# The 160 rows of an expert as 128 + 32 instead of 80 + 80

## The diff under test

The two parts of an expert's rows are 128 and 32 rows. The tiles get 128 partitions; the row fetch becomes two transfers, counted 32 instead of 16; the transposes, the scaling, the two small copies and the accumulating transfers go by parts of n rows. In the parts of DVE, one instruction for both halves becomes one for each part.

```diff
@@ -38,6 +38,7 @@
 FCH = FFN // P
 SLOTS = EXPERTS * CAP
 HALF = CAP // 2
+TAIL = CAP - P
 SPARE = CAP
 ZROWS = 76
 ROW = DIM + EXPERTS + 1
@@ -214,14 +215,14 @@
         g3 = pTf[:, 0:2 * FCH * BANK].rearrange("p (a j c) -> p a j c", a=2, j=FCH)
 
         EWT = sb("EWT", [P, STEP, EW])
-        er = sb("er", [HALF, STEP, 2, ROW])
-        tok4 = sb("tok4", [HALF, STEP, 2])
-        gate4 = sb("gate4", [HALF, STEP, 2])
+        er = sb("er", [P, STEP, 2, ROW])
+        tok4 = sb("tok4", [P, STEP, 2])
+        gate4 = sb("gate4", [P, STEP, 2])
         xeT = sb("xeT", [P, 2, CAP])
         sil4 = sb("sil4", [P, 2, FCH * CAP])
         g4 = sb("g4", [P, 2, FCH * CAP])
         yT = sb("yT", [P, 2, CAP])
-        yr = sb("yr", [HALF, STEP, 2, DIM])
+        yr = sb("yr", [P, STEP, 2, DIM])
 
         ps = es.enter_context(nc.psum_tensor("ps", [P, 8, BANK], F32))
 
@@ -383,8 +384,8 @@
                 sp.dma_start(EWT[:, i, :], ew[e]).then_inc(w_in[i], 16)
 
             def load_rows(e, i):
-                sp.dma_start(er[:, i, :, :], slots[bass.ds(e * CAP, CAP), :].rearrange("(h p) c -> p h c", h=2))\
-                    .then_inc(r_in[i], 16)
+                sp.dma_start(er[:, i, 0, :], slots[bass.ds(e * CAP, P), :]).then_inc(r_in[i], 16)
+                sp.dma_start(er[0:TAIL, i, 1, :], slots[bass.ds(e * CAP + P, TAIL), :]).then_inc(r_in[i], 16)
 
             for i in range(STEP):
                 load_expert(i, i, False)
@@ -490,11 +491,11 @@
                     pool.wait_ge(e_add[i % 2], 32 * (2 * k + i // 2))
 
                 wait_apart(pool, s_blank, e_y, e + 1)
-                for h in range(2):
+                for h, n in enumerate((P, TAIL)):
                     acc = out if i % 2 == 0 else acc1
                     pool.indirect_dma_start(
-                        acc, bass.IndirectOffsetOnAxis(ap=tok4[:, i, h:h + 1].bitcast(I32), axis=0),
-                        yr[:, i, h, :], None, bounds_check=last_row, oob_is_err=True,
+                        acc, bass.IndirectOffsetOnAxis(ap=tok4[0:n, i, h:h + 1].bitcast(I32), axis=0),
+                        yr[0:n, i, h, :], None, bounds_check=last_row, oob_is_err=True,
                         compute_op=ALU.add).then_inc(e_add[i % 2], 16)
 
 
@@ -723,11 +724,11 @@
                         last.then_inc(e_h, 1)
                 if lo <= -1 <= hi:
                     i1 = (i + 1) % STEP
-                    pe.wait_ge(r_in[i1], 16 * (k + 1 + (i + 1) // STEP))
+                    pe.wait_ge(r_in[i1], 32 * (k + 1 + (i + 1) // STEP))
                     if not (isinstance(e, int) and e < 0):
                         pe.wait_ge(e_xT, e + 1)
-                    for h in range(2):
-                        last = tr(ps[:, 0, h * HALF:(h + 1) * HALF], er[:, i1, h, 0:DIM], ident[0:HALF, 0:HALF])
+                    for h, n in enumerate((P, TAIL)):
+                        last = tr(ps[:, 0, h * P:h * P + n], er[0:n, i1, h, 0:DIM], ident[0:n, 0:n])
                     last.then_inc(e_xTp, 1)
                 if lo <= 1 <= hi:
                     pe.wait_ge(e_g, e)
@@ -744,8 +745,8 @@
                     pe.wait_ge(e_yT, e - 1)
                     if not (isinstance(e, int) and e < 3):
                         pe.wait_ge(e_y, e - 2)
-                    for h in range(2):
-                        last = tr(ps[0:HALF, 6, h * P:(h + 1) * P], yT[:, p, h * HALF:(h + 1) * HALF], ident)
+                    for h, n in enumerate((P, TAIL)):
+                        last = tr(ps[0:n, 6, h * P:(h + 1) * P], yT[:, p, h * P:h * P + n], ident)
                     last.then_inc(e_yp, 1)
 
             def ups(c):
@@ -1166,17 +1167,19 @@
                     i2 = (i + 2) % STEP
                     dve.wait_ge(e_yp, e - 1)
                     dve.wait_ge(e_row, e - 1)
-                    gate = gate4[:, i2, :].unsqueeze(2).to_broadcast([HALF, 2, DIM])
-                    dve.tensor_tensor(yr[:, i2, :, :], ps[0:HALF, 6, 0:2 * DIM].rearrange("p (h c) -> p h c", h=2),
-                                      gate, ALU.mult).then_inc(e_y, 1)
+                    for h, n in enumerate((P, TAIL)):
+                        last = dve.tensor_scalar(yr[0:n, i2, h, :], ps[0:n, 6, h * DIM:(h + 1) * DIM],
+                                                 gate4[0:n, i2, h:h + 1], None, ALU.mult)
+                    last.then_inc(e_y, 1)
                 if lo <= 0 <= hi:
 
                     if not (isinstance(e, int) and e < STEP):
                         dve.wait_ge(e_add[p], 32 * (2 * k + i // 2 - 1))
-                    dve.wait_ge(r_in[i], 16 * (k + 1))
-                    dve.tensor_copy(tok4[:, i, :], er[:, i, :, ROW - 1])
-                    dve.tensor_copy(gate4[:, i, :], er[:, i, :, bass.ds(e + DIM, 1)].rearrange("p h a -> p (h a)"))\
-                        .then_inc(e_row, 1)
+                    dve.wait_ge(r_in[i], 32 * (k + 1))
+                    for h, n in enumerate((P, TAIL)):
+                        dve.tensor_copy(tok4[0:n, i, h:h + 1], er[0:n, i, h, ROW - 1:ROW])
+                        last = dve.tensor_copy(gate4[0:n, i, h:h + 1], er[0:n, i, h, bass.ds(e + DIM, 1)])
+                    last.then_inc(e_row, 1)
 
             periods(dve, step, EXPERTS, 1, 2)
```

## The computation

```python
gates = softmax(x @ wg.T)                    # 4096 tokens, 64 experts
w_topk, idx_topk = top_k(gates, 8)           # weights then scaled to sum 1
rank = place of the token in its expert's queue; valid = rank < 160
buf[expert, rank] = x[token]                 # (64, 160, 128)
h = einsum('ech,efh->ecf', buf, expert_w1)   # f = 768
x1, x2 = split(h, 2)
out = einsum('ecf,ehf->ech', x1 * silu(x2), expert_w2)
combined[token] += out[expert, rank] * weight   # where valid
return x + shared(x) + combined
```

## Where the time went without the edit

| | |
|---|---|
| time, median of 3 runs | 724.7 us (723.77 to 727.51) |
| profiled execution | span 724.9 us |
| PE / DVE / ACT / POOL busy | 83% / 54% / 42% / 67% |
| chain of waits, by engine | POOL 32%, PE 26%, issue 22%, DMA 8%, DVE 5%, ACT 3% |
| POOL accumulating transfers (L495) | 128, first at 475.7 us, last at 704.4 us |
| traffic | 103.96 MB, mean 143 GB/s |

### Profiler output for the unedited kernel

The page is one execution under the profiler, slowest core; times in us unless marked ns, Lnnn a source line. Parts: engine busy times, 40 slices in busy tenths (PEclk is TensorE's granted clock), DMA queues, the critical chain, the costliest instruction groups (busy, mean ns, idle before and its releaser), DMA issues.

```text
span 724.9 us, 14790 instructions
## 1 busy us (share of the span) xinstructions
PE 602.1 (83%) x3922; PEld 499.0 (69%) x3922; DVE 391.0 (54%) x1734; ACT 303.8 (42%) x826; POOL 488.9 (67%) x479
## 2 busy tenths in 40 slices
PE   4999969999899989986959992599888889888810
PEld 3888848788678867865735661598788778877810
DVE  3888856888788878865745331133333333333310
ACT  2656546666566656643513120133333333333300
POOL 3666522677777777777777777167777778777770
PEclk9999999999999999998998997699999999999965
DMA  8997203555555543335000110289999899999736
GB/s 257 270 204 149 85 0 121 166 170 169 165 153 169 143 126 103 96 92 178 1 1 16 30 44 1 58 227 242 222 219 227 214 217 224 222 222 215 177 24 117
DMA packets 96761, 103.96 MB, mean 143 GB/s; under 512 B 15398, under 2 KB 83623, under 8 KB 96717
## 3 DMA queue, kind: packets, MB, share of 16 engines
q1 hardware_dynamic: 71356, 88.12, 43.0%
q0 software_dynamic: 25360, 15.36, 13.9%
HBM read 77.94 MB, written 44.90 MB: 169 GB/s over the span
## 4 chain that ended last, share of the span: by engine, by line
POOL 32%; PE 26%; issue 22%; DMA 8%; DVE 5%; ACT 3%; POOLq 0%; SPq 0%; DVEq 0%; ACTq 0%
POOL slots L475 18%; PE ps L615 8%; PE ps L637 8%; POOL out L495 8%; POOL acc L495 5%; PE ps L631 4%; DMA out<-yr,tok 3%; DMA acc<-yr,tok 3%; DMA er<-slots 1%; ACT xn L787 1%; ACT pr L802 1%; PE ps L537 1%; DMA bo_all<-bo 1%; DVE X L940 1%; PE ps L562 1%
## 5 line engine op out<-in xcount | busy, mean ns | idle before, releaser
L475 POOL DMA_INDIRECT slots<-rows,idx x256 | 249.4, 974 | 94.8 <-issue 76.6
L495 POOL DMA_INDIRECT out<-yr,tok x64 | 89.4, 1397 | 46.7 <-issue 20.1
L721 PE MATMUL ps<-xeT,EWT 128*128 128x160 f32 x768 | 115.7, 300 | 0.4 <-ACT xeT L879 0.4
L637 PE MATMUL ps<-V,pT 128*128 128x128 f32 (+1 forms) x832 | 100.4, 278 | 9.6 <-ACT pT L835 9.6
L615 PE MATMUL ps<-KT,q2T 128*128 128x512 f32 (+1 forms) x256 | 104.3, 530 | 3.8 <-ACT pe L853 3.8
L721 PEld LDWEIGHTS ps<-xeT,EWT 128*128 128x128 f32 x768 | 106.3, 190 | 1.2 <-ACT xeT L879 0.6
L495 POOL DMA_INDIRECT acc<-yr,tok x64 | 89.3, 1395 | 23.3 <-issue 19.4
L637 PEld LDWEIGHTS ps<-V,pT 128*128 128x128 f32 (+1 forms) x832 | 96.9, 194 | 10.1 <-ACT pT L835 10.1
L738 PE MATMUL ps<-g,EWT 128*128 128x160 f32 x384 | 68.4, 314 | 23.6 <-DVE g L1163 23.3
L1177 DVE COPY tok<-er 80x2 f32<-80x2 f32 x64 | 12.5, 196 | 125.2 <-DMA acc<-yr,tok 63.4
L738 PEld LDWEIGHTS ps<-g,EWT 128*128 128x128 f32 x384 | 53.9, 189 | 31.4 <-DVE g L1163 31.1
(11 more groups left out here) (129 smaller groups left out, 1017.0 us busy)
## 6 DMA issues: line engine op xcount, KB each, us to landing
EWT<-ew SPq DMA_DIRECT2D x64, 576.0 KB, 4.3
KT<-ctxT SPq DMA_DIRECT2D x16, 800.5 KB
V<-ctxN SPq DMA_DIRECT2D x16, 768.0 KB
slots<-blank SPq DMA_DIRECT2D x2, 3860.0 KB
er<-slots SPq DMA_DIRECT2D x64, 120.6 KB, 3.5
slots<-rows,idx POOLq DMA_INDIRECT x256
acc<-blank SPq DMA_DIRECT2D x1, 2128.0 KB
out<-pe SPq DMA_DIRECT2D x8, 256.0 KB, 2.2
```

The lines of the kernel that those rows point to most:

```text
L475: pool.indirect_dma_start(slots, bass.IndirectOffsetOnAxis(ap=idx[:, r, k:k + 1], axis=0), rows[:, r, :], None, bounds_check=last_slot, oo ...
L495: pool.indirect_dma_start(acc, bass.IndirectOffsetOnAxis(ap=tok4[:, i, h:h + 1].bitcast(I32), axis=0), yr[:, i, h, :], None, bounds_check= ...
L637: last = mm(ps[:, 6, 0:DIM], pT[0:w, o, n * P:(n + 1) * P], V[0:w, before_batch, n, :], start=(n == 0), stop=(n == KCH - 1))
L721: last = mm(ps[:, bank + p, j * CAP:(j + 1) * CAP], EWT[:, i, f0 + j * P:f0 + (j + 1) * P], xeT[:, p, :], start=True, stop=True)
```

## Expected

It took POOL's issuing of accumulating transfers, 3.39 us per expert's pair, as the bound. The forecast of 721.5 us was placed between no change and a small gain from POOL, with a range of 703 to 730 us.

## Timing with the edit

About level: a run takes 0.36% more time than it did.

| | before | after |
|---|---|---|
| time, median of 18 runs | 726.02 us | 728.73 us |
| ratio, 95% interval | | 1.0036 (1.002 to 1.0052) |
| profiled execution, span | 724.9 us | 726.9 us |
| start of POOL's first and last accumulating transfer | 475.7, 704.4 us | 477.1, 706.6 us |

The account below looks back on a forecast made before the run.

Parts of the forecast that it names:

- within 0.5%: The case that the whole kernel's time stays within 0.5% of before; chance 0.40, against 0.42 for faster and 0.18 for slower.
- POOL's sum stays: Expert stage: issuing 128 and 32 rows costs POOL 2.79 us as before, so the time stays; called the likeliest single case.
- POOL gets cheaper: Expert stage: POOL gives back 0.42 us per expert, some 0.3 us gets through, 19 us in all, so about 705 us.
- An 80-row transfer may be a dear count: POOL's accumulating transfers: 80 rows cost unusually much, so the 128-row transfer comes near 0.97 us instead of 1.395 us.
- the two explanations: For a plain 128-row scatter at 974 ns beating 80 accumulating rows: either accumulation is dear, or 80 rows is.
- Most of DVE's extra work should vanish: DVE, expert stage: extra copies and multiplication add at most 0.4 us per expert, mostly absorbed in 125 us of idle time.
- POOL sets the pace: Expert stage: POOL's pairs follow every 3.39 us, 217 of 230 us; PE and transfers are 0.3 to 0.5 us behind.
- Its 2.9 us: PE in the expert stage: the least time it needs per expert, taken as 186.0 / 64.
- the share of 0.85: DMA engines: the part of the 230 us expert stretch they are busy, taken as about 3.05 us per expert.
- PE transposes the same 160 columns: PE in the expert stage: the change leaves the number of transposed columns at 160.
- The strongest way to slower: DVE's copies ahead of the next g: 0.2 us per expert coming through would cost 13 us, so 737 us.

## Review

### Why the prediction was wrong

**The main cause.** The change replaces two small copies on DVE by four, in a place where DVE's time counts: behind the landing of an older add, on which DVE waits, and ahead of the next `g` (the first matrix product's gated result, which the second product needs) and of the signal that releases the next fetch of rows. With 128 + 32 rows and all of DVE's work joined again the kernel took 724.74 us, ratio 1.0003 (0.9977 to 1.0029); with the four copies alone put back 1.0036 (1.0007 to 1.0065), as much as the whole change, 1.0036 (1.002 to 1.0052); with the divided scaling alone put back 1.0005 (0.9982 to 1.0028). And with parts of 80 + 80 or 96 + 64 rows but the instructions of the change the kernel was slow all the same, 1.0055 (1.0031 to 1.008) and 1.0051 (1.0029 to 1.0073).

**The forecast, a small gain to 721.5 us, went the wrong way.** The measured 728.73 us lies inside its range of 703 to 730, and the loss of 0.36% inside the case "within 0.5%", which had a chance of 0.40; but the change lost, 2.6 us, where a gain of 3.2 us was forecast. The forecast stood between "POOL's sum stays" and "POOL gets cheaper", and charged nothing for DVE. Both failed:

- *An 80-row transfer may be a dear count, and 128 rows come near 0.97 us.* They took 1.54 us and 32 rows 1.33 us, a pair 2.87 instead of 2.79 us. Of the two explanations that the prediction named it leaned on the wrong one: as plain scatters the 80-row transfers took 0.92 us against 1.40, so accumulation is what is dear. The plain 128-row scatter of the profile before was no measure for an accumulating one.
- *Most of DVE's extra work should vanish, on an engine that idles 125 us.* The idle time is a wait for a landing, and the copies stand behind it. `g` came 0.56 us after the landing instead of 0.40, and the row fetch 0.65 us instead of 0.51. This is the step that decided the sign. For the scaling the sentence held: divided, it cost nothing that could be measured (1.0005, 0.9982 to 1.0028); the scaled rows lie ready some 3 us before POOL takes them.

**POOL sets the pace, with PE and the transfers 0.3 to 0.5 us behind.** Half right. With the accumulation left out, and POOL's transfers at 0.92 us, the kernel took 690.53 us, 35 us less or 0.54 us per expert, so the adds do set the pace, and PE, then busy for 146.25 of 150 us at 3.0 us per expert, lies about where the prediction put it. (Its 2.9 us came by dividing the stretch's 186.0 us by 64 experts; the stretch holds the first products of 59 only, which would make 3.15.) The transfers lie nearer than it said: the share of 0.85 takes in the end of the stage, where no more weights are fetched, and in the kernel before the DMA engines were busy for 0.93 of the time from 500 to 650 us.

But POOL's issue is only one of two bounds that lie on each other. The other, as the traces have it, is the landing of the adds of the expert two before, which go to the same tensor, plus 0.7 to 1.1 us until POOL starts. With the means of the profile before, two experts take 2.79 + 0.31 + 2.99 + 0.9 = 7.0 us by the landing, 3.5 us each, and 3.40 by the issue. This would be why POOL's extra 0.08 us did not show, though 64 x 0.08 = 5 us: with 128 + 32 rows and all of DVE's work joined, the pairs landed 2.62 us after their end on average instead of 2.99, which makes 2.87 + 0.31 + 2.62 + 0.9 = 6.7 us or 3.35 each, below the 3.48 of the issue; POOL's waits fell from 10.9 to 4.5 us in the profiled executions, and the time was that of before. The last transfer of a pair has 32 rows there and not 80. No run took that size alone, but with divided copies it made little: 2.91 us with 128 + 32 rows against 2.98 with 80 + 80. Why the landing came sooner stays open.

The Trainium skill, DMA: Bandwidth & Descriptors, section "Anatomy of one DMA — SWDGE (gpsimd) path", gives a fit of 2.0 us plus bytes / 436e3 for one transfer issued from GpSimd. By it 80 rows (41 KB) and 32 rows (16 KB) differ by less than 0.1 us, an estimate from that page; the traces here have 2.99 us in the kernel before and 2.62 us in the one with 128 + 32 rows and DVE's work joined, from the end of the issue to the landing, so bytes alone are not the explanation.

**PE transposes the same 160 columns.** The columns are the same and the time is not: the `er` transposes went from 20.9 to 30.3 us of busy time. It had room: PE's idle time ahead of the second product, where it waits for `g`, fell from 23.6 to 13.2 us, and the kernel with 128 + 32 rows and DVE's work joined carries the longer transposes and stands at 1.0003.

**The strongest way to slower named the right place and the wrong price.** It said that the copies stand ahead of `g` and that 0.2 us per expert, if it came through, would make 13 us. `g` moved by 0.16 us, and the whole loss was 2.6 us, 0.04 us per expert. A delay of `g` is passed on only in part: twelve more copies in that place, in the kernel before, moved `g` by 0.67 us and cost 4.9 us (1.0068, 1.0044 to 1.0092), 0.08 us per expert.

**How the delay reaches the end** is read from the traces, and not shown by a run of its own. A later `g` makes the second product later, and the fetch of weights four experts ahead, which waits for that product, is issued later: 1.7 us after the end of a pair in the 128 + 32 kernels with joined copies and 2.0 us with divided ones; 1.95 us in the kernel before and 2.76 us with twelve copies added to it. The landings move with it, from 2.6 or 2.7 to 2.8 or 2.9 us after the pair, and from 2.99 to 3.2. Weights and adds share DMA engines that are busy for 0.85 of the stage. The landing then holds back POOL and DVE, and the ring would be closed. With 80 + 80 rows this does not show: the instructions of the change moved the weights from 1.95 to 2.06 us and the landing not at all (2.98), in an execution that was one of that kernel's fastest.

**What stays open.** At the rate of the twelve copies, 0.0068 for 0.67 us, the change's 0.16 us would cost 0.0016, about half of 0.0036. Four extra copies ahead of `g` gave 1.0024 (1.0005 to 1.0044) and four behind the scaling 1.0012 (0.9994 to 1.0031), which does not part the two places. The added copies also left out one thing that the change's copies do: they did not delay the next row fetch, which stayed at 0.51 us behind the first copy, where all kernels with divided copies have 0.65 us. Whether the rest of the loss is this later row fetch, a steeper start of the path by `g`, or the width of the intervals, no run told. The second row fetch of each expert was not tried alone either, but it is in the kernel with DVE's work joined, which lost nothing.

### What to carry to other kernels

Idle time in front of an instruction says that the engine waits, not that work put behind that wait is free: ask on which side of the wait the new instructions stand, and which signals they delay. When an engine looks saturated and its gaps read "issue", look for what had to land before each start; a second bound close behind the first swallows most of a change to either. And compare a transfer's cost with one of the same kind: a plain scatter is no measure of an accumulating one.

### What the runs showed of the hardware

- POOL's time to issue an indirect transfer of 512-byte rows with accumulation: 1.33 us for 32 rows, 1.40 for 64 and for 80, 1.42 for 96, 1.54 for 128. Without it 0.92 us for 80 rows, and 0.97 us for 128 rows of 772 bytes. Most of it does not depend on the rows: four times the rows cost 16% more. The Trainium skill, in the same page and section, calls the generation of descriptors a small, variable part of a transfer; in this kernel the trace has POOL busy for 2.8 us of every 3.4 with issuing two such transfers, and does not say how much of that is the generation of descriptors.
- Small copies of 80 x 2 elements on DVE that wait for nothing start every 0.07 us, though each is listed with 0.16 us: twelve of them took 0.96 us.
- Dividing a scaling of 256 columns (0.41 us) into two of 128 columns gave 0.59 us, and the part of 32 partitions took as long as that of 128 (329 and 345 ns on average).
